# A transformer decoder on one core: level 1's output weights centred once, and the variance products of centred norms moved one step ahead

## The chip, the cores and the metric

The kernel runs on one core of a Trainium2 chip. Its time is the device time in microseconds (us) of that core, from the first to the last instruction and what lies around them. The kernel before took 4950.58 us (median of 3 runs, 4944.87 to 4964.6).

The engines: TensorE (PE; PEld is its weight load) multiplies matrices into PSUM, which has 8 banks of 128 x 512 float32; VectorE (DVE) and ScalarE (ACT) work element by element; GpSimd (POOL) does some sums and the indirect stores; SyncE (SP) issues most of the transfers. Each engine takes its instructions in program order and waits on semaphores.

## The reference, cut to what matters

A decoder with post-norm residuals over 32 sequences of 128 tokens with 128 features, in four levels. Each level is three parts, and every part is followed by a layer norm of the sum:

```
x = _layernorm(x + part(x))        # 12 times: L0 attn, xattn, ffn; L1 attn, xattn, ffn; ...
```

The part that the change is about is the attention of level 1, which is itself four layers deep:

```
for d in range(4):                                   # inside _L1_attn_ref
    y = y + self_attention(layer_norm(y, ln1_g[d], ln1_b[d]), Wq[d], Wk[d], Wv[d], Wo[d], bo[d])
    y = y + gelu(layer_norm(y, ln2_g[d], ln2_b[d]) @ W1[d] + b1[d]) @ W2[d] + b2[d]
```

(shortened, with the names of the reference). A layer norm takes the mean over the 128 features from its input, then the mean of the squares of what is left (the variance), and scales by the root of its inverse. If a sum's input x has mean 0 over the features, and the rows of the matrix and the bias that are added to it have mean 0 as well, the sum has mean 0 and the first step of the norm has nothing to do.

## The kernel before, in words

**Layout.** Features lie on the 128 partitions, tokens along the free axis. A group is 8 sequences; there are 4 groups. A group has two chains (c = 0 and 1) of 4 sequences, so a tile of a chain is 128 x 512 float32, one PSUM bank. `sequence` (line 162) lists the steps of a part for one group; `whole` (268) puts part 0 of groups 0 to 3 first, then level 0's experts, then part 1 of groups 0 to 3 (level 0's combine, all of level 1 up to its router), level 1's experts, and so on. `segments` (282) cuts the list into segments: the norms that come ahead of a stage, and the stage (mha, mlp, xattn, route, linear, experts).

**A norm.** On TensorE `centre` (741) multiplies a chain's tile by the matrix `center` (identity less 1/128) into a bank; ScalarE's `square` (1428) squares that bank into the tile `sq`; TensorE's `variance` (752) multiplies `sq` by `average`; ScalarE's `inverse_deviation` (1435) takes Ln and Exp; VectorE's `apply` (1786) scales. A norm marked `centred` has no centring product, and its square reads the input tile itself. In `sequence` the norms after level 0's and level 3's cross-attention, L1_0_ln1, L1_xattn_ln, L2_attn_ln, L2_ln1, L2_ffn_ln, L3_attn_ln and L3_ffn_ln1 are marked so; L1_1 to L1_3's ln1, the four ln2 and L1_attn_ln are not. For the marked ones, the weights ahead of them are centred once at the start (lines 587 to 600), as they lie in SBUF all the time. Level 1's Wo and W2 are not among these: they are streamed, for each group anew, by SyncE through four slots (`load_weights`, 2637).

**Order of the work.** Every engine walks the segments in the same way. A segment's norms and the head of its stage (`mha_head`, 772: q, k, v) form a `front`, one generator for each chain (1383 on TensorE, 1743 on ScalarE, 2489 on VectorE), with two steps for each norm. On TensorE the first step issues `centre` and the second `variance`; on ScalarE the square and the inverse; on VectorE nothing and the apply. Stages step through fronts by hand:

- The body of a stage takes the first two steps of chain 0's next front (`step(then)`). In `mha` (834) TensorE takes the first at t = 9 ahead of `attend` of the last tile and the second behind it, ahead of `output` of chain 1 (lines 968 to 988). In `keyed_mha` (990; L1_xattn, L2_a1, L2_a2, L3_ffn) it takes the first at the head of t = 9 (line 1116) and the second behind `attend`. In `mlp` (1202) it takes them behind the second and the fourth down-product of chain 1.
- `crossing` (319) takes the steps between two stages: where there are several norms, chain 1's and chain 0's in turn; then one step of chain 1; then, ahead of an mha, the head of chain 0 and the next step of chain 1; then the rest of chain 0's front. Chain 1's last steps are taken inside the next stage (`hooks`, `drained`; in `mlp` after the second up-product; in `xattn` and `route` after chain 0's first products).

**Fills.** `warm` (722) and `fill` (731) issue bf16 products of 512 columns whose results nobody reads, to keep TensorE busy in a wait. `centre` issues 3 for chain 1's first norm (`waiting`, 737), `variance` of a centred norm one more than that; `attend` issues 3 ahead of the last tile.

**Banks.** `Banks.take` (372) hands out banks in rings; taking one waits for whoever freed it last. The bank of a centring product is freed by the norm's apply.

**Transfers at the start.** SyncE's program loads x and the context of group 0, issues 36 transfers that zero the buffer `expert_rows`, loads the second context and x of groups 1 to 3 (lines 2682 to 2690), and then goes through the stream of weights (2699), each with a wait for its slot.

## Time and profile before

| | |
|---|---|
| time, median of 3 runs | 4950.58 us |
| all runs | 4964.6, 4944.87, 4950.58 us |
| profiled execution, its own time | 4961.5 us |
| its span (first to last instruction) | 4959.2 us |
| TensorE matmul busy | 4381.3 us (88%), 36517 instructions |
| VectorE busy | 2406.9 us (49%), 6528 |
| ScalarE busy | 2320.5 us (47%), 7413 |
| GpSimd busy | 535.4 us (11%), 623 |
| mean granted clock of TensorE | 0.952 of full speed |
| moved by DMA | 183.75 MB |

Busy time is what the profiler recorded between start and end of an engine's instructions; matmuls overlap at their ends, and the fills count as busy. The granted clock is what the throttle let TensorE have: 1.00 is 2.4 GHz, its other level is 1.2 GHz.

### The profile page before, as it was taken

To read this page: it belongs to the slowest core of one execution; us is meant where nothing else is said; L and a number is where in the kernel's file an instruction comes from. 1 tells how busy PE (TensorE), PEld (TensorE's weight loads), DVE (VectorE), ACT (ScalarE), POOL (GpSimd) and SP (SyncE) were. 2 spreads that over 40 slices of the span, in tenths; PEclk is the share of its full clock that TensorE was granted. 3 is DMA by queue.
4 is the path that set the end of the run, shared out by engine and by line. 5 is a ranking of instruction groups with operands and counts; after the bars stand their busy time and mean duration, and the time that the engine had idled before them with its cause. 6 is when DMAs were issued, how large, how long until landed. Compare 5 with 4: busy or idle time off the path is not lost.

```text
span 4959.2 us, 95405 instructions
## 1 busy us (share of the span) xinstructions
PE 4381.3 (88%) x36517; PEld 2539.9 (51%) x36517; DVE 2406.9 (49%) x6528; ACT 2320.5 (47%) x7413; POOL 535.4 (11%) x623
## 2 busy tenths in 40 slices
PE   7888998988998998997899888998889887998896
PEld 4444674454454454456554454454554454554592
DVE  5555225546546545544463555436553455536423
ACT  4555434444444444442354546445554546445342
POOL 0111340001001001005210001100020001100150
PEclk9989999999999999999899999999999999999897
DMA  5000460000000000005300000000000000000172
GB/s 198 11 11 11 118 183 16 14 8 26 14 8 26 14 8 16 9 3 169 95 14 14 9 6 10 24 14 1 6 24 14 10 6 10 10 2 1 47 227 79
DMA packets 107774, 183.75 MB, mean 37 GB/s; under 512 B 13344, under 2 KB 69408, under 8 KB 107200
## 3 DMA queue, kind: packets, MB, share of 16 engines
q1 hardware_dynamic: 92544, 147.51, 10.0%
q0 software_dynamic: 13632, 28.04, 1.6%
q8 instruction: 299, 4.90, 0.4%
q10 hardware_dynamic: 1152, 2.10, 0.1%
q14 instruction: 147, 1.20, 0.1%
HBM read 126.36 MB, written 51.23 MB: 36 GB/s over the span
## 4 chain that ended last, share of the span: by engine, by line
PE 68%; DVE 15%; ACT 8%; issue 4%; DMA 2%; POOL 1%; another core or an unknown queue 1%; SPq 0%; ACTq 0%; DVEq 0%; POOLq 0%
PE bank L727 6%; PE bank L886 6%; PE bank L760 4%; PE bank L903 3%; PE bank L1225 3%; PE bank L748 3%; PE bank L1325 3%; PE bank L1336 3%; PE bank L1207 3%; PE bank L807 3%; PE bank L1040 3%; PE bank L1024 3%; PE bank L734 2%; DVE rowmax L2030 2%; PE bank L872 2%
## 5 line engine op out<-in xcount | busy, mean ns | idle before, releaser
L1567 ACT ACTIVATE work<-bank,rowmax 128x128 f32<-128x128 f32 x2048 | 719.3, 391 | 205.0 <-DVE rowmax L2030 195.4
L727 PE MATMUL bank<-mask_causal,identb 128*128 128x512 bf16 x2103 | 570.6, 395 | 27.6 <-DVE qd L1872 8.7
L1567 ACT ACTIVATION_READ_ACCUMULATOR work<-bank,rowmax 128x1 f32 x2048 | 471.2, 230 | 0.4 <-issue 0.3
L2030 DVE TENSOR_REDUCE rowmax<-bank 128x4 f32<-128x512 f32 (+1 forms) x640 | 349.1, 579 | 241.0 <-PE bank L886 233.6
L903 PE MATMUL bank<-ident,work 128*128 128x128 f32 x2048 | 331.6, 292 | 109.4 <-DVE probsT L2096 86.7
L1910 DVE TENSOR_REDUCE rowmax<-bank 128x4 f32<-128x308 f32 (+1 forms) x512 | 275.6, 580 | 312.0 <-PE bank L1029 167.1
L1501 ACT ACTIVATE probsT<-bank 77x512 f32<-77x512 f32 (+1 forms) x512 | 276.9, 591 | 240.2 <-PE bank L1059 240.2
L903 PEld LDWEIGHTS bank<-ident,work 128*128 128x128 f32 x2048 | 251.0, 148 | 211.2 <-DVE probsT L2096 130.8
L727 PEld LDWEIGHTS bank<-mask_causal,identb 128*128 128x128 bf16 x2103 | 200.8, 101 | 272.7 <-issue 98.0
L1441 ACT ACTIVATE part<-bank,eps 128x512 f32<-128x512 f32 x232 | 157.8, 680 | 371.4 <-PE bank L760 367.5
L886 PE MATMUL bank<-km,q 32*128 32x512 f32 (+1 forms) x1280 | 312.9, 565 | 0.0
L2096 DVE COPY probsT<-bank 128x512 f32<-128x512 f32 (+1 forms) x544 | 291.8, 557 | 36.5 <-PE bank L903 34.2
L760 PE MATMUL bank<-sq,average 128*128 128x512 f32 x464 | 262.5, 653 | 29.3 <-ACT sq L1432 28.3
L2586 POOL COPY spread<-small 128x2 f32<-128x2 f32 x48 | 9.3, 194 | 2499.3 <-ACT spreadT L1669 2460.1
L1432 ACT ACTIVATE sq<-bank 128x512 f32<-128x512 f32 (+1 forms) x160 | 94.1, 588 | 357.5 <-PE bank L748 356.1
L734 PE MATMUL bank<-mask_causal,identb 128*128 128x512 bf16 x772 | 222.7, 399 | 40.2 <-DVE hn L1810 16.5
L2607 POOL DMA_INDIRECT pair_rows<-qd,dest x234 | 224.7, 960 | 254.8 <-DVE qd L2449 209.5
L942 PE MATMUL bank<-probsT,vm 128*32 128x128 f32 x4096 | 194.8, 285 | 46.0 <-DVE probsT L2096 21.1
L1325 PE MATMUL bank<-qd,slot 128*128 128x256 f32 x936 | 226.2, 385 | 0.8 <-issue 0.8
L1731 ACT ACTIVATE work<-bank,slot 128x256 f32<-128x256 f32 x312 | 133.3, 474 | 193.0 <-PE bank L1325 191.1
L942 PEld LDWEIGHTS bank<-probsT,vm 128*32 128x32 f32 x4096 | 133.2, 113 | 136.4 <-issue 105.0
L1336 PEld LDWEIGHTS bank<-slot,work 128*128 128x128 f32 x1560 | 192.2, 192 | 5.9
(357 smaller groups left out, 7934.5 us busy)
## 6 DMA issues: line engine op xcount, KB each, us to landing
slot<-in_w_L_ffn SPq DMA_DIRECT2D x78, 578.0 KB
slot<-in_w_stream SPq DMA_DIRECT2D x41, 512.0 KB
expert_rows<-slot SPq DMA_DIRECT2D x36, 516.0 KB, 6.4
slot<-in_w_L_ffn SPq DMA_DIRECT2D x39, 450.0 KB
qd<-expert_rows SPq DMA_DIRECT2D x117, 129.0 KB
back<-pair_rows SPq DMA_DIRECT2D x24, 512.0 KB, 4.3
slot<-in_w_stream SPq DMA_DIRECT2D x16, 256.0 KB
pair_rows<-qd,dest POOLq DMA_INDIRECT x234
```

Of the source, the lines that this page charges most:

```text
L727: nc.tensor.matmul(b[:], identb[:], mask["causal"][:].unsqueeze(1).to_broadcast([P, 4, P]), start=True, stop=True)
L734: nc.tensor.matmul(b[:], identb[:], mask["causal"][:].unsqueeze(1).to_broadcast([P, 4, P]), start=True, stop=True)
L760: nc.tensor.matmul(b[0:rows, 0:w], average[0:rows, 0:rows], B["sq"][c][0:rows, 0:w], start=True, stop=True).then_inc(*made("variance", (n, ...
L886: nc.tensor.matmul(banks.where(("scores", n, c, s, r))[:, 0:J * nk], B["q"][c][g32, s * P:(s + 1) * P], km[c][g32, s, 0:J, 0:nk], start=no ...
L903: ins = nc.tensor.transpose(b[0:nk, j * P:(j + 1) * P], probs[t % 2][:, r, j, 0:nk], ident[:])
L942: ins = nc.tensor.matmul(b[g32, 0:P], vals[c][0:nk, s, j, g32], pr[0:nk, r, j, :], start=(j == 0), stop=(j == J - 1))
L1325: nc.tensor.matmul(b[:, 0:ROW_BLOCK], E(st, k, w)[:, m * P:(m + 1) * P], src, start=True, stop=True).then_inc(*made(label, (n, k, m)))
L1336: ins = nc.tensor.matmul(cols(b, s), hid[k % 2][:, m, s * P:(s + 1) * P], w[:, m * P:(m + 1) * P], start=(m == 0), stop=(m == M - 1))
L1501: nc.scalar.activation(probsT[t % 2][0:nk, r, :, :], banks.where(("keyed", n, c, s, r))[0:nk, :] .rearrange("p (j t) -> p j t", j=4), ACT. ...
L1567: ins = nc.scalar.activation(out, raw, ACT.Exp, bias=top, accum_out=expsum[t % 2][:, 4 * r + j:4 * r + j + 1])
L2030: V.tensor_reduce(m[:, 4 * r:4 * r + J], banks.where(("scores", n, c, s, r))[:, 0:J * nk] .rearrange("p (j k) -> p j k", j=J), AX_X, ALU.m ...
L2096: ins = V.tensor_copy(out, raw)
```

## The change

Level 1's Wo and W2 (128 + 512 columns for each depth, here called outs) are loaded once at the start into the tiles `back`, which are free then, centred by VectorE inside the attention of level 0 (groups 0 and 1, at t = 4 and 5), and stored to a buffer `w_outs` in HBM. The streamed loads of level 1 take those columns from `w_outs`, so each such load becomes two. The biases bo and b2 are centred with the others at the start. The eight norms named above as not marked are marked `centred`. In TensorE's `front` a centred norm now issues its variance product in the first of its two steps and nothing in the second, except for chain 1 ahead of an mha; this holds for the norms that were already marked, too. In `keyed_mha` the first of the two steps for the next front moves back to the second, unless D is 32. The fills ahead of chain 1's ln2 variance are raised by 2, to 6.

The diff, without the lines that pass the new field along:

```
+OUT_COLS = 128 + 512
+OUTS = {}
@@ sequence
-            e = norm(n + "_ln1", y, e, "hn", g=n + "_ln1", centred=i == 0)
+            e = norm(n + "_ln1", y, e, "hn", g=n + "_ln1", centred=True)
-            e = norm(n + "_ln2", "y", e, "hn", g=n + "_ln2")
+            e = norm(n + "_ln2", "y", e, "hn", g=n + "_ln2", centred=True)
-        e = norm("L1_attn_ln", "u", e, X)
+        e = norm("L1_attn_ln", "u", e, X, centred=True)
@@ setup
+        centred_biases += [f"L1_{i}_{b}" for i in range(DEPTH) for b in ("bo", "b2")]
+        outs = [t[:].rearrange("p i s d -> p (i s d)")[:, 0:OUT_COLS] for t in back]
@@ TensorE, variance
                     if st["centred"]:
                         fill(b, waiting(c, i) + 1)
+                    if c and untagged(n)[0] in [f"L1_{d}_ln2" for d in range(DEPTH)]:
+                        fill(b, 2)
@@ TensorE, keyed_mha
-                        if t == GROUP + 1:
+                        if t == GROUP + 1 and D == 32:
                             step(then)
...
                         if t == GROUP + 1:
+                            if D != 32:
+                                step(then)
                             step(then)
@@ TensorE, front
+                def at_once(seg, c):
+                    return c == 0 or not seg["stage"] or seg["stage"]["kind"] != "mha"
...
                         centred_in, variance_in = norm_rings(seg, c, i)
+                        if st["centred"] and at_once(seg, c):
+                            variance(st, c, variance_in, i)
+                            yield
+                            yield
+                            continue
                         centre(st, c, centred_in, i)
@@ VectorE, mha
+                    def centre_outs(i):
+                        w = outs[i % 2].rearrange("p (m d) -> p m d", d=P)
+                        mean = lcol[0][:, 0:OUT_COLS // P]
+                        dve.wait_ge(*have(f"outs_loaded{i % 2}", i))
+                        link(V.tensor_reduce(mean, w, AX_X, ALU.add))
+                        link(V.tensor_scalar(mean, mean, 1.0 / P, None, ALU.mult))
+                        V.tensor_tensor(w, w, mean.unsqueeze(2).to_broadcast([P, OUT_COLS // P, P]), ALU.subtract
+                                        ).then_inc(*made("outs_centred", i))
+
                     for t in range(GROUP + 2):
+                        if n in (tagged("L0_attn", 0), tagged("L0_attn", 1)) and t in (4, 5):
+                            centre_outs(2 * st["group"] + t - 4)
                         if t < GROUP:
                             row_max(t)
@@ VectorE, list_blocks
+                    if st["shared"]:
+                        dve.wait_ge(*have("outs_kept0", DEPTH - 2))
@@ SyncE
+                    if p["outs"]:
+                        own, at = p["width"] - p["outs"][0], p["outs"][1]
+                        sp.dma_start(slots[p["slot"]][:, 0:own], src[:, 0:own] ...)
+                        sp.dma_start(slots[p["slot"]][:, own:p["width"]], io["w_outs"][:, at:at + p["outs"][0]] ...)
+                        return
...
+                def load_outs(i):
+                    if i >= 2:
+                        sp.wait_ge(*have(f"outs_kept{i % 2}", i - 2))
+                    for p in stream:
+                        if p["name"] in (tagged(f"L1_{i}", 0), tagged(f"L1_{i}_mlp", 0)):
+                            ...
+                            sp.dma_start(outs[i % 2][:, at:at + n], io["w_stream"][:, end - n:end] ...)
+                def keep_outs(i):
+                    sp.wait_ge(*have("outs_centred", i))
+                    sp.dma_start(io["w_outs"][:, i * OUT_COLS:(i + 1) * OUT_COLS], outs[i % 2] ...)
...
                 for g in range(1, GROUPS):
                     load(g)
+                load_outs(0)
+                load_outs(1)
+                keep_outs(0)
+                keep_outs(1)
+                load_outs(2)
+                load_outs(3)
+                keep_outs(2)
+                keep_outs(3)
...
+                    if p["name"] == tagged("L1_0", 0):
+                        for h in range(2):
+                            sp.wait_ge(*have(f"outs_kept{h}", DEPTH - 2 + h))
                     load_weights(i, p)
```

## Rows read from the trace of the kernel before

**Rows 1.** The page, the chain that ended last: shares of the span by engine.

```profile
PE 68%; DVE 15%; ACT 8%; issue 4%; DMA 2%; POOL 1%; another core or an unknown queue 1%; SPq 0%; ACTq 0%; DVEq 0%; POOLq 0%
```

**Rows 2.** Timeline, MLP to attention, group 1: start, duration, instruction [idle before <-releaser].

```profile
1269.00 0.75 DVE L2200 SCALAR_TENSOR_TENSOR y<-bank,small,y 128x512 f32<-128x512 f32 x1 [7.23 <-PE bank L1225]
1270.52 1.02 PE L748 MATMUL bank<-y,center 128*128 128x512 f32 x2
1271.38 1.88 PE L1225 MATMUL bank<-work,slot 128*128 128x512 f32 x4
1273.30 0.75 DVE L2200 SCALAR_TENSOR_TENSOR y<-bank,small,y 128x512 f32<-128x512 f32 x1 [3.54 <-PE bank L1225]
...
1275.53 0.75 DVE L1804 SCALAR_TENSOR_TENSOR hn<-bank,small,part 128x512 f32<-128x512 f32 x1 [1.49 <-ACT part L1444]
...
1276.86 1.93 PE L807 MATMUL bank<-hn,slot 128*64 128x512 f32 x4 [0.16 <-DVE hn L1810]
...
1278.72 1.12 PE L760 MATMUL bank<-sq,average 128*128 128x512 f32 x2
```

**Rows 3.** Timeline, attention to MLP, the same layer.

```profile
1249.69 0.27 PE L916 MATMUL bank<-ident,spread 128*64 128x128 f32 x1
...
1250.00 0.27 ACT L1590 ACTIVATE spreadT<-bank 64x128 f32<-64x128 f32 x1 [2.22 <-PE bank L916]
1250.66 0.81 PE L734 MATMUL bank<-mask_causal,identb 128*128 128x512 bf16 x3
...
1251.40 0.63 PE L942 MATMUL bank<-probsT,vm 128*32 128x128 f32 x8
...
1252.56 0.28 DVE L2120 TENSOR_TENSOR oL<-bank,spreadT 64x128 f32<-64x128 f32 x1
1253.18 1.02 PE L962 MATMUL bank<-oL,slot 128*128 128x512 f32 x2
...
1254.24 0.75 DVE L2130 SCALAR_TENSOR_TENSOR y<-bank,small,y 128x512 f32<-128x512 f32 x1 [1.39 <-PE bank L962]
...
1261.83 3.70 PE L1207 MATMUL bank<-hn,slot 128*128 128x512 f32 x8 [0.17 <-DVE hn L1810]
```

**Rows 4.** Busy by stretch: us, engines' busy time (x), PEclk, DMA share, GB/s.

```profile
1177.00:1181.00 4.00, 4.00 (x15) 1.86 (x13) 1.58 (x7) 0.87 (x2) 3.20 (x5) 0.60 0.15 50
1249.00:1262.00 13.00, 12.54 (x47) 5.39 (x46) 4.91 (x11) 5.60 (x9) 0.00 (x0) 1.00 0.07 20
```

**Rows 5.** Timeline, fills ahead of chain 1's centring at L1_3's ln2, group 0.

```profile
1021.78 0.82 PE L734 MATMUL bank<-mask_causal,identb 128*128 128x512 bf16 x3 [2.03 <-DVE hn L1810]
```

**Rows 6.** Timeline, from L2_attn into the norms behind it, group 0.

```profile
2511.56 0.63 ACT L1432 ACTIVATE sq<-u 128x512 f32<-128x512 f32 x1
2511.76 1.08 PE L942 MATMUL bank<-probsT,vm 128*32 128x128 f32 x32
...
2513.86 1.02 PE L962 MATMUL bank<-q,small 128*128 128x512 f32 x2
...
2515.71 0.63 ACT L1432 ACTIVATE sq<-u 128x512 f32<-128x512 f32 x1 [0.30 <-DVE u L2130]
...
2517.55 0.69 ACT L1441 ACTIVATE part<-bank,eps 128x512 f32<-128x512 f32 x1 [0.62 <-PE bank L760]
```

**Rows 7.** Timeline, chain 1's Ln behind L3_attn, group 0.

```profile
2892.80 0.69 ACT L1441 ACTIVATE part<-bank,eps 128x512 f32<-128x512 f32 x1 [2.18 <-PE bank L760]
```

**Rows 8.** Timeline of VectorE and SyncE; DMA to landing of the loads of x.

```profile
73.35 1.29 DVE L2030 TENSOR_REDUCE rowmax<-bank 128x4 f32<-128x512 f32 x2 [1.56 <-PE bank L886]
...
73.83 0.43 SPq L2649 DMA_DIRECT2D slot<-in_w_stream  x1
...
DMA to landing us min/median/max: 3.1/5.1/5.6
```

**Rows 9.** Timeline, attention to MLP, L1_0 of group 1: spread and up-products.

```profile
1178.04 0.42 PE L916 MATMUL bank<-ident,spread 128*64 128x128 f32 x1
...
1192.47 2.84 PE L1207 MATMUL bank<-hn,slot 128*128 128x512 f32 x6 [0.17 <-issue]
```

More of the change, by code:

```diff
@@ L98, in shared_pieces @@
                           (f"L1_{i}_Wo", 128)]
+        OUTS[f"L1_{i}"] = (128, i * OUT_COLS)
         out[f"L1_{i}_mlp"] = [(f"L1_{i}_W1", 512), (f"L1_{i}_W2", 512)]
+        OUTS[f"L1_{i}_mlp"] = (512, i * OUT_COLS + 128)
     for a in ("L2_a1", "L2_a2"):
@@ L122, in blocks_of @@
         for b in range(BLOCKS):
-            out.append(dict(name=f"{name}_b{b}", group=None, entries=[], column=0, width=width, block=(name, b),
+            out.append(dict(name=f"{name}_b{b}", group=None, entries=[], column=0, width=width, block=(name, b), outs=None,
                             freed=[("rows", (name, b))]))
@@ L2648, in load_weights @@
                         src = io["w_stream"][:, p["column"]:p["column"] + p["width"]]
+                    if p["outs"]:
+                        own, at = p["width"] - p["outs"][0], p["outs"][1]
+                        sp.dma_start(slots[p["slot"]][:, 0:own], src[:, 0:own]
+                                     ).then_inc(*made(f"weights{p['slot']}", p["name"] + "_in", 16))
+                        sp.dma_start(slots[p["slot"]][:, own:p["width"]], io["w_outs"][:, at:at + p["outs"][0]]
+                                     ).then_inc(*made(f"weights{p['slot']}", p["name"], 16))
+                        return
                     sp.dma_start(slots[p["slot"]][:, 0:p["width"]], src
                                  ).then_inc(*made(f"weights{p['slot']}", p["name"], 16))
+                def load_outs(i):
[3 more added lines that the diff above has]
+                        if p["name"] in (tagged(f"L1_{i}", 0), tagged(f"L1_{i}_mlp", 0)):
+                            n, at = p["outs"][0], p["outs"][1] - i * OUT_COLS
+                            end = p["column"] + p["width"]
+                            sp.dma_start(outs[i % 2][:, at:at + n], io["w_stream"][:, end - n:end]
+                                         ).then_inc(*made(f"outs_loaded{i % 2}", i if at else ("o", i), 16))
+                def keep_outs(i):
+                    sp.wait_ge(*have("outs_centred", i))
+                    sp.dma_start(io["w_outs"][:, i * OUT_COLS:(i + 1) * OUT_COLS], outs[i % 2]
+                                 ).then_inc(*made(f"outs_kept{i % 2}", i, 16))
                 def load_rows(name, k):
@@ L2889, in program @@
         io["expert_rows"] = nc.dram_tensor("expert_rows", (ROWS, ROW), F32, kind="Internal").ap()
+        io["w_outs"] = nc.dram_tensor("w_outs", (P, DEPTH * OUT_COLS), F32, kind="Internal").ap()
         io["kept"] = nc.dram_tensor("kept", (P, BATCH * P), F32, kind="Internal").ap()
```

2 lines of the change are left out of this document (1 added, 1 removed).

## The prediction, as it was made before the result

> **What bounds the kernel now.** I read the page first, then the timeline where the edited norms stand, then the DMA and clock views. The page's chain of waits [rows 1] gives TensorE two thirds of the span: nearly everything runs through its queue in program order, so a change of that order counts. Level 1 has 16 layers (4 depths, 4 groups), each with two norms per chain; the change removes their centring product and moves the variance product.
>
> **Units.** Behind a centring product the next one starts 0.86 us later (1270.52 to 1271.38) [rows 2]: that is what a float32 product of 512 columns costs in the queue. Its result starts the next engine 1.06 after its own start (1253.18 to 1254.24) [rows 3]. Three fills take 0.74 with their handover, so a fill is 0.22. A square takes 0.63 and is usable 0.67 after its start, a residual 0.75.
>
> **Attention to MLP (ln2), 16 times.** Before, TensorE at t = 9 does: turn the spread (1249.69), centre chain 0, three fills, attend (1251.40), variance 0, output(1) (1253.18), centre 1, four up-products with variance 1 among them, a warm of four, and up(1) at 1261.83 [rows 3]. It is busy 12.54 of 13 us there [rows 4]: the crossing is bound by TensorE, not by a wait. After, variance 0 stands in the first step, ahead of attend, and waits for a square that ScalarE starts after its spread copy (1250.00 + 0.27): square 1250.30, variance 0 at 1250.97, free at 1251.83. The three fills, meant for a wait that is now over, still stand ahead of attend: it starts at 1252.56, 1.16 late. VectorE's context ends 1.44 after attend's start (1252.56 + 0.28 before), so output(1) starts at 1254.06, 0.88 late. Then chain 1 gains: residual 1255.12 to 1255.87, square at once, variance 1 at 1256.58 with its six fills hidden in that wait. But all four up(0) products now stand behind it: 1257.44 + 4 x 0.86 + warm 0.86 = 1261.74, against 1261.83. What goes away is TensorE's work (two products); waits of about 2.0 us (0.94 for the square, 0.66 for the context, 0.37 for the second square) take its place. Gain **0.1** a layer. In two of the 16 layers the fills before centre 1 also waited 2.03 us until chain 0's norm gave up its bank [rows 5]; the centring bank is gone, and about 1.4 of it comes back. Sum: 14 x 0.1 + 2 x 1.5 = **-4.4**.
>
> **MLP to attention (ln1), 12 times.** Variance 0 now stands where centring stood, between chain 1's second and third down-products. Its square is ready: residual 0 ends at 1269.75 [rows 2], square by 1270.42, one fill from 1270.52, variance 0 at 1270.75. The third down-product starts at 1271.61, 0.23 late, residual 1 at 1273.53. VectorE applies norm 0 behind residual 1, from 1274.20 (in before 1275.53), and q, k follow 1.33 later: 1275.53 for 1276.86. Then four fills (0.86) stand between k and variance 1, on the path: 1278.15 for 1278.72. Gain 0.55: **-6.6**. At the entry of the cross-attention (4 times) the residual has a second addition, so VectorE reaches norm 0 later and the same sum gives 0; one of the four has a bank wait of the kind of rows 5, worth about **-3.7**.
>
> **Norms ahead of a router (8 times).** The keyed attentions' first step moves to where the second was, so chain 0's variance stays in its place. Chain 1's goes ahead of the logits; ScalarE takes chain 0's rows before it inverts chain 1 in either order. Between 0 and four fills (0.86); I take 0.25: **-2.0**.
>
> **Level 2's first crossing, 4 times, the largest loss.** After L2_attn three norms follow, two already centred. (a) Variance 0 now waits ahead of attend: square 2511.56 + 0.67 = 2512.23 [rows 6], + 0.86 + 0.74: attend at 2513.83 for 2511.76; output(1) 1.5 later at 2515.3 for 2513.86. +1.45. (b) The step order makes chain 0's *second* norm pass chain 1's *first*: its variance waits for a square that ScalarE runs after chain 1's square. Square 1 at 2517.16 (2515.71 + 1.45), the other done by 2518.40, variance 2518.42 to 2519.28, then chain 1's four fills 0.86, its variance at 2520.2, its Ln at 2521.2 for 2517.55. ScalarE does chain 1's Ln and Exp before chain 0's second, which the path needs: **+3.65** each, **+14.6**. The same exchange of places in the entry of level 1 for groups 1 to 3 costs a square and a product less 0.15: 1.35 each, **+4.1**.
>
> **L3_attn, 4 times.** Step (a) again, by my estimate 2.2 us on output(1). Chain 1's variance comes in ahead of the whole cross-attention head; before, its Ln was at 2892.80 behind head, scores and four fills [rows 7]. ScalarE still copies chain 0's values first, and those move back by 2.2 + 0.86. Net Ln(1) some 1.05 later, between -1 and +2.2: **+4.2**.
>
> **Centring the weights once.** VectorE waits for the first weights ahead of the row maxima of t = 4 in L0_attn of group 0, at 73.35 [rows 8]. SyncE issues that load behind 36 zeroing transfers and the loads of x; the first issue after those is at 73.83. Landing takes 3.1 to 5.6 us; with the queue full I take the long end: 79.7. Two 640-column operations (at most 640/512 of 0.75, 0.94 each) and a small one: 2.0. Row maxima at 81.7: **+8.4**, nothing else hides it, as ScalarE waits for those maxima. The other three centrings find their weights and the 1.56 us idle ahead of the maxima [rows 8]: 0.45 each, 1.3 together. **+9.7**, between 6.9 and 12. SyncE waits between its loads and stores, ahead of the shared weights and contexts, but those are due hundreds of us later: nothing. The 32 loads split in two cost 0.4 us of SyncE each, two layers ahead of use: nothing; uncovered, 13.
>
> **Sum.** -4.4 - 6.6 - 3.7 - 2.0 + 14.6 + 4.1 + 4.2 + 9.7 = **+15.9**. The profiled execution took 4961.5 us (span and 2.3 around it), 10.9 above the median of the three runs; 4977.4 in its terms, on the median **4966.5**. About 0.5%, 25 us, is what a measurement of this kernel can tell from no change; the sum lies inside it.
>
> **Rivals.**
> *Clock (slower).* The waits that replace TensorE's work in the 16 ln2 crossings drop its clock. For it: where the granted clock was 0.60 of full speed [rows 4], between 1.2 and 2.4 GHz, the same crossing took 14.43 us from spread to up(1) [rows 9] against 12.14 [rows 3], 2.29 more. Against it: the new waits are under 1 us each, six fills stand in the longest. If it happened in all 16: + 37, 5003; from four crossings on it decides the sign beyond 0.5%. The Trainium skill (TensorE: Matmul & The Clock Gate, "A second HAM failure mode") has TensorE fall and rise between its two levels where it idles briefly between groups of products. By that rule this rival holds; the trace bears it out only in crossings that follow longer waits, so it gets the smaller chance.
> *Full gain (faster).* Each of the 32 crossings returns its centring product and handover, 1.1 us, because the early variance is hidden: -35. With the losses in level 2 at half and the load's 9.7, -14: 4937. For more than 0.5% the exchange in level 2 must cost nothing as well: 4925. Against it: rows 3 and 4, a queue already full.
> *The load is not late*, having been issued early enough: -8.4, 4958. Against it: the order in SyncE's queue.
> *The change doesn't do what it says:* the centred copy might reach the slots too late. Slots are loaded two layers ahead; 0.03.
>
> **Numbers.** Chance of the forecast (4940 to 4975) 0.6 with the load's rival inside it; clock, or larger losses in level 2, 0.3; full gain beyond 0.5% 0.1. These are the chances of within 0.5%, slower and faster. Lower end: every ln2 crossing 1.1 better (-16) and level 2 at half (-11) give 4939. Upper end: the clock in eight crossings (+18) and the load's upper bound (+2.3) give 4987; I put 4990.
>
> **What would show it.** Right: the row maxima of t = 4 near 81 us; attend about 1.2 us later after the spread in level 1 and 2 us in L2_attn; up(1) unmoved, 12 us after the spread; q, k of ln1 1.3 us nearer to the down-products; chain 1's Ln in L2's crossing 3.6 us later. Wrong: up(1) 1 us or more nearer to the spread; the granted clock below full in level 1's crossings; chain 1's variance ahead of chain 0's second in L2.

## The result, and the profile after

The changed kernel takes 4995.38 us (median of 11 runs, 4976.81 to 5024.52), the kernel before 4950.58 (11 runs): a ratio of 1.009, with a 95% interval of 1.0066 to 1.0115. That is 45 us slower (33 to 57), against a forecast of 16 slower; the time lies 5 us above the upper end of the range, and the sign is the one of the forecast's sum, but its size is not. The profiled execution has a span of 4991.5 us, 32.3 more than before's.

The chain of waits of the changed kernel, from its page, as shares by engine:

```profile
PE 67%; DVE 15%; ACT 8%; issue 4%; DMA 2%; SPq 2%; POOL 1%; another core or an unknown queue 1%; DVEq 0%; POOLq 0%; ACTq 0%
```

Against [rows 1] one entry is new: SPq, SyncE's queue, rose from 0% to 2%. The chain now passes through the transfers queued ahead of the output weights. The timeline of the start says the same (columns as in rows 2; TensorE's start, then VectorE and SyncE around the first centring):

```profile
14.24 5.68 PE L628 MATMUL bank<-small,center 128*128 128x1 f32 x26 [2.80 <-DVE small L601]
24.68 11.21 PE L733 MATMUL bank<-mask_causal,identb 128*128 128x512 bf16 x44 [3.91 <-PEq L533]
35.73 3.60 PE L815 MATMUL bank<-x,small 128*128 128x512 f32 x8
...
77.91 1.94 SPq L2698 DMA_DIRECT2D back<-in_w_stream  x4
83.30 0.82 DVE L2159 TENSOR_REDUCE lcol<-back 128x5 f32<-128x640 f32 x1 [7.67 <-DMA back<-in_w_stream]
...
84.36 0.83 DVE L2161 TENSOR_TENSOR back<-back,lcol 128x640 f32<-128x640 f32 x1
85.11 1.28 DVE L2049 TENSOR_REDUCE rowmax<-bank 128x4 f32<-128x512 f32 x2
```

The row maxima of t = 4 start at 85.11 for 73.35 [rows 8]. Of these 11.76 us, 7.9 are the load with its centring (forecast 8.4). The other 3.85 were there before the first attention began: the first line has 26 rows of TensorE (two for each product), where before had 10, because the eight further biases named in the diff are centred there as well (in the kernel before, the product on x starts at 31.88, here at 35.73).

The crossing from attention to MLP of level 1, the same layer as [rows 3], TensorE's timeline:

```profile
1256.24 0.27 PE L924 MATMUL bank<-ident,spread 128*64 128x128 f32 x1
1256.35 0.38 PE L740 MATMUL bank<-mask_causal,identb 128*128 128x512 bf16 x1
1257.40 1.12 PE L768 MATMUL bank<-sq,average 128*128 128x512 f32 x2 [0.66 <-ACT sq L1451]
1258.36 0.81 PE L740 MATMUL bank<-mask_causal,identb 128*128 128x512 bf16 x3
1259.10 0.63 PE L950 MATMUL bank<-probsT,vm 128*32 128x128 f32 x8
...
1260.69 1.10 PE L970 MATMUL bank<-oL,slot 128*128 128x512 f32 x2 [0.71 <-DVE oL L2139]
1261.63 1.46 PE L740 MATMUL bank<-mask_causal,identb 128*128 128x512 bf16 x6
1263.29 1.13 PE L768 MATMUL bank<-sq,average 128*128 128x512 f32 x2 [0.21 <-ACT sq L1451]
...
1268.55 3.60 PE L1217 MATMUL bank<-hn,slot 128*128 128x512 f32 x8
```

Behind the spread, attend starts after 2.86 us (1.71 before: 1.15 late, forecast 1.16), output(1) after 4.45 (3.49: 0.96 late, forecast 0.88), up(1) after 12.31 (12.14: 0.17 late, forecast 0.1 early). The new waits are in brackets: 0.66, 0.71, 0.21. From MLP to attention, the layer of [rows 2]:

```profile
1275.62 0.75 DVE L2230 SCALAR_TENSOR_TENSOR y<-bank,small,y 128x512 f32<-128x512 f32 x1 [8.50 <-PE bank L1235]
1277.35 1.02 PE L768 MATMUL bank<-sq,average 128*128 128x512 f32 x2
1278.21 1.88 PE L1235 MATMUL bank<-work,slot 128*128 128x512 f32 x4
...
1282.12 1.93 PE L815 MATMUL bank<-hn,slot 128*64 128x512 f32 x4
...
1284.86 1.02 PE L768 MATMUL bank<-sq,average 128*128 128x512 f32 x2
```

From chain 0's residual, q follows after 6.50 for 7.86 (forecast 6.53), chain 1's variance after 9.24 for 9.72 (forecast 9.15): a gain of 0.48.

Behind L2_attn and L3_attn of group 0 (answering [rows 6, 7]), TensorE and ScalarE:

```profile
2535.55 0.63 ACT L1451 ACTIVATE sq<-u 128x512 f32<-128x512 f32 x1
...
2539.52 1.10 PE L970 MATMUL bank<-q,small 128*128 128x512 f32 x2 [0.51 <-DVE q L2141]
...
2542.72 1.12 PE L768 MATMUL bank<-sq,average 128*128 128x512 f32 x2 [1.67 <-ACT sq L1451]
2544.55 1.02 PE L768 MATMUL bank<-sq,average 128*128 128x512 f32 x2
2545.61 0.69 ACT L1460 ACTIVATE part<-bank,eps 128x512 f32<-128x512 f32 x1 [2.94 <-PE bank L768]
...
2911.95 1.10 PE L970 MATMUL bank<-q,small 128*128 128x512 f32 x2 [1.68 <-DVE q L2132]
2919.52 0.67 ACT L1460 ACTIVATE part<-bank,eps 128x512 f32<-128x512 f32 x1
2921.63 1.39 PE L1171 MATMUL bank<-x,small 128*128 128x512 f32 x2 [1.60 <-DVE x L1814]
```

Chain 0's second variance (2542.72) stands ahead of chain 1's first (2544.55). Chain 1's Ln comes 10.06 us after chain 0's square for 5.99 before: 4.07 late (forecast 3.65). In L3's crossing output(1) is 2.4 late against the last spread, chain 1's Ln and second head 1.9 (forecast 1.05).

So in each place that the working looked at closely, the order did about what it said. What it had no term for stands in the rows of the clock (columns as in rows 4). First the two stretches behind the waits of L3's crossing, in the changed kernel:

```profile
2907.00:2922.00 15.00, 10.60 (x70) 5.67 (x71) 5.13 (x11) 5.04 (x11) 0.00 (x0) 1.00 0.00 1
2922.00:2937.00 15.00, 14.61 (x59) 9.68 (x58) 5.37 (x11) 4.54 (x10) 0.00 (x0) 0.66 0.00 0
```

After waits of 1.04, 1.68, 0.64 and 1.60 us the granted clock falls to its lower level, 1.2 for 2.4 GHz, and 10.2 us pass at half clock. The crossing takes 51.95 us for 46.30 between the row maxima on both sides; the order accounts for 1.9 of these 5.65.

To separate the two everywhere, four profiles of each kernel were laid side by side, segment by segment between the row maxima that stand on both sides of a crossing (the further three of each kernel are among the experiments). Sums of a class, mean of the four after less mean of the four before, in us; the third column takes off 0.40 us for each us at half clock (the slope with which the same segment's time follows its half-clock time among profiles of one kernel):

```
class (segments)                     time   at half clock   less the clock   forecast
start to the first row maximum (1)   +3.7        0.0             +3.7           none
L0_attn of group 0, the load (2)     +8.9       +6.8             +6.2           +9.7
level 1, ln1 and ln2 (12)            -6.4       +3.3             -7.7  \
into the cross-attention (4)         -4.6       -3.6             -3.2  /       -14.7
entries to level 1 (3)               +8.5      +12.1             +3.6           +3.1
cross-attentions of level 1 (4)      +3.5       +8.7              0.0            0
behind L2_attn (4)                  +20.1      +11.2            +15.6          +14.6
behind L3_attn (4)                  +11.0      +11.9             +6.2           +4.2
into L3's router (3)                 -5.8       -6.8             -3.1           -1.0
all else                             -3.6       -6.5             -1.0            0
sum                                 +35.3      +37.0            +20.5          +15.9
```

(The forecast of 3.1 is the 4.1 of the exchange less 1.0 for the routers of level 1, which lie in the same segments.) The profiles' 35 us lie inside the timed 33 to 57. Of them 20.5 are order and setup, and at this price 14.8 the clock. The price of 0.40 is a mean: in the segment of the load it is nearer 0.28 (66.5 and 66.7 us with 6.8 at half clock, 69.5 with 17.1 in profiles of the changed kernel), since part of the stretch was a wait.

Four profiles of each kernel are a small sample for the clock's part: the half-clock time of one kernel differs by 50 to 70 us between them, and 8.7 of the 37 us, the line of the cross-attentions, come mostly from a single stretch (see again). The record also holds span and mean granted clock of every execution. The 21 of the changed kernel have a mean clock of 0.9509; twice what is missing to 1, times the span, is 491 us at half clock. The 67 of the kernel before have 0.9564, 431 us. The difference is 60 us, with 15 as its two standard errors. At 0.40 that makes 24 of the 46.5 us between the mean spans, and leaves 23 for order and setup: the clock is about half of the loss.

### The profile page after: what moved, and what is told of

It reads as the page before. It is cut to its first block, busy times and chain, and to the rows that moved or that the text cites. A ratio compares the mean times of both kernels' runs of the same rounds, so it can differ in the third digit from the quotient of the medians.

```text
span 4991.5 us, 95359 instructions
## 1 busy us (share of the span) xinstructions
PE 4356.8 (87%) x36501; PEld 2538.3 (51%) x36501; DVE 2413.0 (48%) x6548; ACT 2326.5 (47%) x7413; POOL 535.6 (11%) x623
## 4 chain that ended last, share of the span: by engine, by line
PE 67%; DVE 15%; ACT 8%; issue 4%; DMA 2%; SPq 2%; POOL 1%; another core or an unknown queue 1%; DVEq 0%; POOLq 0%; ACTq 0%
PE bank L733 6%; PE bank L894 5%; PE bank L768 5%; PE bank L911 3%; PE bank L1217 3%; PE bank L1235 3%; PE bank L1335 3%; PE bank L740 3%; PE bank L1346 3%; PE bank L1048 3%; PE bank L815 3%; PE bank L1032 2%; DVE rowmax L2049 2%; PE bank L880 2%; PE bank L754 2%
## 5 line engine op out<-in xcount | busy, mean ns | idle before, releaser
L733 PE MATMUL bank<-mask_causal,identb 128*128 128x512 bf16 x2103 | 568.9, 394 | 28.9 <-DVE qd L1891 8.7
L740 PE MATMUL bank<-mask_causal,identb 128*128 128x512 bf16 x868 | 252.8, 402 | 36.4 <-DVE hn L1829 12.4
L1346 PE MATMUL bank<-slot,work 128*128 128x128 f32 x1560 | 192.6, 275 | 0.0
```

Of the source, the lines that this page charges most:

```text
L733: nc.tensor.matmul(b[:], identb[:], mask["causal"][:].unsqueeze(1).to_broadcast([P, 4, P]), start=True, stop=True)
L740: nc.tensor.matmul(b[:], identb[:], mask["causal"][:].unsqueeze(1).to_broadcast([P, 4, P]), start=True, stop=True)
L1346: ins = nc.tensor.matmul(cols(b, s), hid[k % 2][:, m, s * P:(s + 1) * P], w[:, m * P:(m + 1) * P], start=(m == 0), stop=(m == M - 1))
```

## The experiments

All ratios are to the kernel before, timed on the same chip beside each.

**again**: the changed kernel without an edit. The first profile had one stretch that no other had (TensorE busy all the time at half clock):

```profile
2190.00:2200.00 10.00, 10.00 (x139) 7.92 (x133) 2.51 (x8) 2.91 (x7) 0.00 (x0) 0.50 0.02 4
2210.00:2220.00 10.00, 10.00 (x149) 7.84 (x145) 2.40 (x8) 3.92 (x10) 0.00 (x0) 0.50 0.01 2
```

> The changed kernel once more. In its first profile one stretch of 44.4 us at half the full clock stood in the cross-attention of group 3 (from 2188 us), and that attention took 18 us more than before; groups 0 to 2 had none. Theory 'chance': such a stretch comes from the single execution, so here group 3's cross-attention is at full clock apart from at most 7 us, and the span falls by about 18 us to near 4973. Theory 'order': the new order causes it, so a stretch of over 20 us at half clock stands again at that place and the span stays near 4991. In both the row maxima of t = 4 in the first attention start near 85 us, 11.8 later than before.

Measured: ratio 1.0098 (1.0066 to 1.013), span 4980.9. The same place in this profile:

```profile
2190.00:2200.00 10.00, 9.49 (x234) 7.49 (x232) 4.10 (x14) 5.80 (x14) 0.00 (x0) 1.00 0.01 2
2200.00:2210.00 10.00, 9.49 (x238) 7.42 (x232) 4.57 (x14) 5.50 (x14) 0.00 (x0) 1.00 0.01 3
```

Full clock, and 234 products for 139 in 10 us. The stretch belonged to one execution; it cost that profile 18.4 us, and none of the other seventeen profiles has it, so it is not put down to the change. The span fell by 10.6, not 18, since other stretches came in. The ratio stayed.

**early_outs**: the load ahead of the zeroing.

```diff
                 load(0)
+                load_outs(0)
+                load_outs(1)
                 load_context(0)
                 for i in range(ZEROING):
...
-                load_outs(0)
-                load_outs(1)
                 keep_outs(0)
```

> The first two pairs of output weights are loaded ahead of the 36 zeroing transfers and of the later loads of x; all else is the changed kernel. Theory 'place in SyncE's queue': VectorE no longer waits (7.67 us idle ahead of the first centring in the changed kernel), the row maxima of t = 4 start near 77.3 instead of 85.1 (before's 73.35 plus 3.85 that the start is late already plus at most 2 for the centring itself: 77.3 to 79.2), so 6 to 8 us are returned against the changed kernel. Rival 'the transfer itself': the two loads take their time wherever they are issued, and delay the loads of x behind them: under 2 us returned, or the first products of the first attention start later than 35.73.

Measured: 4976.8 us, 1.0069 (1.0043 to 1.0096), 15 us less than again. VectorE's timeline:

```profile
75.89 0.81 DVE L2159 TENSOR_REDUCE lcol<-back 128x5 f32<-128x640 f32 x1
...
76.94 0.82 DVE L2161 TENSOR_TENSOR back<-back,lcol 128x640 f32<-128x640 f32 x1
77.68 2.67 DVE L2049 TENSOR_REDUCE rowmax<-bank 128x4 f32<-128x512 f32 x4
```

No wait is left, and the row maxima stand at 77.68: before's 73.35 and the late start's 4.2. The centring's own 1.8 us cost next to nothing (0.1), as the row maxima of t = 4 had 1.56 us of idle time ahead of them [rows 8]. The place in SyncE's queue was the cause.

**l1_only**: the early variance in level 1's norms alone; elsewhere the order of before.

```diff
+                    names = [untagged(t["name"])[0] for t in seg["norms"]]
+                    if not all(n.startswith("L1_") and n != "L1_xattn_ln" for n in names):
+                        return False
                     return c == 0 or not seg["stage"] or seg["stage"]["kind"] != "mha"
...
-                        if t == GROUP + 1 and D == 32:
+                        if t == GROUP + 1:
                             step(then)
...
-                            if D != 32:
-                                step(then)
                             step(then)
```

> The early variance stays in the norms of level 1 (ln1, ln2, L1_attn_ln); in segments with two or three norms, ahead of routers and after the keyed attentions the order of before stands again. Theory 'step exchange' (the recorded sum): 21 us come back against the changed kernel (14.6 + 4.1 + 4.2 - 2.0): some 4 us in each of the four crossings after L2_attn, 1.4 in each of the entries to level 1 in groups 1 to 3, about 1 in each after L3_attn. Rival 'clock': these crossings differ between the two profiles only where the stretches at half clock differ; then the segments after L2_attn take within 1 us of the changed kernel's once their clock is equal, and the time does not move.

Measured: 4954.25 us, 1.0018 (0.9992 to 1.0045): 37 us below again, more than the 21 expected. Behind L2_attn of group 0 the crossing takes 42.84 us as before (42.81), behind L3_attn 46.30 (46.30). Between the layers of level 1 the gain of 0.52 to 0.74 stays, apart from the third layer of group 0 (0.03, as in the changed kernel). Step exchange stands, and it takes stretches at half clock with it: the twelve executions have 457 us of them in the mean, the six of again 486. That is where more came back than the order's 21.

**no_order**: the centred weights, but every variance where it was.

```diff
-                    return c == 0 or not seg["stage"] or seg["stage"]["kind"] != "mha"
+                    return False
...
-                    if c and untagged(n)[0] in [f"L1_{d}_ln2" for d in range(DEPTH)]:
-                        fill(b, 2)
```

(the steps of the keyed attentions as in l1_only)

> The output weights are centred and the centring products of level 1 are gone, but every variance stays in its norm's second step as before (and the two extra fills ahead of ln2's second variance are left out). Theory 'TensorE's queue bounds the crossing': each of the 32 crossings of level 1 gives back its centring product, 0.6 to 1.1 us, 20 to 35 us in all, less 11.8 for the setup: 8 to 23 us below before, and 30 or more below the changed kernel. Rival 'the early variance is what gives the gain': without it the pair of norms of a layer gains no more than the 0.6 us that the changed kernel shows, and the time is near before plus 2.

Measured: 4981.67 us, 1.0087 (1.0053 to 1.0121). By the ratio that is 43 us slower than before, of which the setup is 11.8. Both theories missed: with 128 rows of centring gone from TensorE, level 1 became slower. TensorE's timeline in ln2 of one layer:

```profile
895.96 1.02 PE L968 MATMUL bank<-oL,slot 128*128 128x512 f32 x2
899.05 2.70 PE L1213 MATMUL bank<-hn,slot 128*128 128x512 f32 x4 [2.07 <-issue]
```

The clock behind it, by stretch (columns as in rows 4):

```profile
900.00:905.00 5.00, 5.00 (x11) 2.03 (x10) 0.00 (x0) 0.54 (x1) 0.00 (x0) 0.66 0.00 0
```

Where centring chain 1 had kept TensorE at work it now waits 2.07 us for chain 0's norm (the row names no releaser; VectorE ends that norm at 898.96), and the clock falls for 3.4 us. Take the nine segments from one layer to the next that are at full clock in every profile of the kernel before (three in group 0, the last two of the other groups; the inner layers from here on): six of them have that stretch and cost 1.7 to 2.0 us more than before, three do not and cost 0.2.

**no_order_fed**: no_order with filling products in that wait.

```diff
-                    pe.wait_ge(*input_of(st["after"], 0))
-                    up(0, 0)
+                    up(0, 0, 8 if n.startswith("L1_") else 0)
...
+                        fill(b, fills)
+                        if c == 0 and m == 0:
+                            pe.wait_ge(*input_of(st["after"], 0))
```

> no_order with 8 filling products (1.7 us) ahead of the first up-product in level 1, where TensorE otherwise waits 2.07 us for chain 0's norm. In no_order the layers whose granted clock stayed full cost 0.2 us more than before, those in which it fell to half for 3.4 us cost 1.9. Theory 'the centring products held the clock': half-clock stretches vanish from the layers of level 1, each costs 0.0 to 0.4 more than before, and some 18 us of no_order's 36 come back. Rival 'the wait itself is the loss': each layer still costs 1.9 at full clock and the time stays within 5 us of no_order's.

Measured: 4953.96 us, 1.0031 (1.0014 to 1.0048): by the ratios 28 us came back, more than the 18 expected, and what is left, 15, is little more than the setup. No stretch at half clock is left in the nine inner layers, and each costs 0.0 to 0.7 more than before; in the mean of the executions the time at half clock is 436 us, for 493 in no_order. What the removed products had done was hold the clock.

**first_only**: only a segment's first norm is early.

```diff
-                        if st["centred"] and at_once(seg, c):
+                        if st["centred"] and i == 0 and at_once(seg, c):
```

> The changed kernel, but only a segment's first norm has its variance early; second norms go back to their own steps, so chain 0's second variance no longer passes chain 1's first. Theory 'two causes' (recorded: 1.45 for the wait ahead of attend, 2.2 more for the exchange): the crossing after L2_attn in group 0 takes 1.5 to 1.7 us more than before instead of 4.1, the crossing after L3_attn is as in the changed kernel (chain 1's second head 1.9 late). Rival 'the wait ahead of attend is all of it': still 3.5 to 4.1 there. Rival 'clock': the crossings after L2_attn and L3_attn in groups 1 to 3 keep 5 to 8 us of loss by stretches at half clock, and the whole time stays within 5 us of the changed kernel's; by the first theory it falls by 10 (4 x 2.5) or more.

Measured: 4966.76 us, 1.0032 (1.0017 to 1.0046), about 30 us below the changed kernel. ScalarE behind L2_attn, group 0:

```profile
2524.74 0.63 ACT L1451 ACTIVATE sq<-u 128x512 f32<-128x512 f32 x1
...
2530.64 0.63 ACT L1451 ACTIVATE sq<-u 128x512 f32<-128x512 f32 x1 [2.70 <-DVE u L2149]
2531.23 0.63 ACT L1451 ACTIVATE sq<-x 128x512 f32<-128x512 f32 x1
2532.48 0.69 ACT L1460 ACTIVATE part<-bank,eps 128x512 f32<-128x512 f32 x1 [0.62 <-PE bank L768]
```

Chain 1's Ln comes 7.74 us behind chain 0's square, for 5.99 before and 10.06 in the changed kernel: the wait ahead of attend is 1.75 of the loss (forecast 1.45), the exchange 2.32 (forecast 2.2). The crossings behind L3_attn, which have one norm, stay as in the changed kernel (50.40, 50.31, 55.74, 49.86 us).

The entries to level 1 show how the exchange and the clock hang together. TensorE's q of chain 0 at the entry of group 1, in the changed kernel:

```profile
1139.45 2.58 PE L815 MATMUL bank<-hn,slot 128*64 128x512 f32 x4 [2.91 <-DVE hn L1829]
```

and in first_only:

```profile
1143.44 1.93 PE L815 MATMUL bank<-hn,slot 128*64 128x512 f32 x4 [1.67 <-DVE hn L1829]
```

Before, the wait was 1.67 as well. Behind the longer one 3.4 us pass at half clock (q itself takes 2.58 for 1.93). All four profiles of the changed kernel have 13.7 us or more at half clock in this segment, those of before 6.8 to 10.2, first_only 10.2.

**fed**: the changed kernel with fills in its new waits.

```diff
+                        if c == 0:
+                            fill(b, dict(L2_attn_ln=4, L3_attn_ln=4, L2_ln1=6).get(untagged(n)[0], 0))
...
+                        if c and untagged(n)[0] == "L3_attn":
+                            fill(b, 6)
                         pe.wait_ge(*have("context", (n, c, PER - 1)))
...
+                    if c and untagged(n)[0] == "L3_xattn":
+                        fill(b, 6)
...
+                    if c == 0 and untagged(n)[0] == "L2_a1_lnx":
+                        fill(b, 8)
```

> The changed kernel with filling products in waits that its order leaves on TensorE in level 2 and 3: 4 more ahead of the first variance after L2_attn and L3_attn, 6 ahead of L3_attn's output(1) (wait 1.68), 6 ahead of L2_ln1's variance (wait 1.67), 8 ahead of the next centring (wait 3.55), 6 ahead of the cross-attention's second head (wait 1.60). Theory 'the rest of the loss is clock': half-clock time in the eight crossings after L2_attn and L3_attn falls (78 us in the first profile of the changed kernel), the one after L3_attn in group 0 costs 1.9 more than before instead of 5.65, and 10 to 30 us come back. Rival 'program order': the crossings cost the same, 4.1 and 5.6, or more by the fills' 0.2 us each where a wait was short, and the time stays within 5 us of the changed kernel's or rises.

Measured: 4973.43 us, 1.0077 (1.006 to 1.0094); the interval meets the changed kernel's, so the time alone settles little. The rows and the clock do. TensorE's timeline, the fills ahead of output(1) and the second head, group 0:

```profile
2915.15 1.47 PE L740 MATMUL bank<-mask_causal,identb 128*128 128x512 bf16 x6 [1.60 <-DVE q L2140]
...
2926.07 1.12 PE L1179 MATMUL bank<-x,small 128*128 128x512 f32 x2 [0.30 <-DVE x L1822]
```

The clock there, by stretch:

```profile
2919.00:2929.00 10.00, 9.70 (x47) 5.56 (x47) 3.67 (x6) 2.84 (x8) 0.00 (x0) 1.00 0.00 0
```

All four crossings behind L3_attn run at full clock (0 us for 37.5 in the first profile), and group 0's takes 49.31 us: 3.0 more than before, not 5.65. It is not 1.9 because the six fills ahead of output(1) themselves waited 1.60 us for the bank that the context gives back and then stood on the path. Behind L2_attn half clock fell from 41 us to 24. In the mean its six executions have 436 us at half clock, and the kernel before, timed beside them, 425: the clock is nearly given back, and the kernel is still 34 us slower by the means. That is the order, the setup and what the fills themselves cost on the path. Clock and order each cost a part, by this experiment.

**before_again, before_3, before_4, after_3, after_4**: both kernels without an edit, for the table above.

> The kernel before once more, for a second profile of it. Its first profiled execution took 4961.5 us, 11 to 16 above the medians of its timed runs, and held 476.5 us at half clock. Theory 'chance': that execution held more stretches at half clock than the kernel usually has, above all in the crossings at 2600, 3283, 3430, 3849 and 4550 us, where l1_only with the same order shows 15 us less; here the span is 4940 to 4950 and the half-clock total 440 to 460 us, and every segment agrees within 0.2 us where the half-clock time agrees. Theory 'the profile is representative': span within 4 us of 4959 and a total within 10 us of 476.

> The kernel before, a third profile: span 4935 to 4962, less 0.40 us for each us at half clock within 4 us of 4770 (4959.2 - 0.40 x 476.5 = 4768.6; 4939.9 - 0.40 x 423.2 = 4770.6).

> As before_3; the mean of the four profiles at half clock is 420 to 475 us.

> The changed kernel once more, a third profile. Segments of equal half-clock time have been equal within 0.2 us in every profile so far, and 1 us at half clock has cost 0.40 us. Theory 'order plus clock': the span is 4970 to 4995, and less 0.40 us for each us at half clock it agrees within 4 us with the first two (4991.5 - 0.40 x 494.5 = 4793.7; 4980.9 - 0.40 x 456.1 = 4798.5). Rival: a residue of 10 us or more that neither explains.

> As after_3. The mean half-clock time of four profiles against four of the kernel before gives the clock's share: 10 us (25 us more at half clock by two profiles of each) by the theory, 18 if all of the timed 45 us that the order's 27 leave is clock, none by the rival.

```
             span      at half clock   span less 0.40 of it
before       4959.2       476.5          4768.6
before_again 4939.9       423.2          4770.6
before_3     4944.6       428.9          4773.0
before_4     4948.7       452.4          4767.7
changed      4991.5       494.5          4793.7
again        4980.9       456.1          4798.5
after_3      4964.4       452.5          4783.4
after_4      4996.7       524.1          4787.1
```

The profile on which the prediction rests had the most half-clock time of its four: its 31 us above the mean, at 0.40, are 12.5, about the 10.9 that it stood above the median. Of the kernel before, the right column agrees within 5.3 us, as expected; of the changed kernel only within 15, where 4 were expected. The largest piece is not the clock's price: the segment with the experts of level 1 took 218.1 us in one profile and 211.0 in another, with 30.7 us at half clock in both, and its cause was not looked for. The mean half-clock time is 445.2 before and 481.8 after (each counts some 2.5 us that lie behind the last instruction).

**best_a**: l1_only, the early load, and fewer warming products at the start to take in the biases.

```diff
-                warm(40)
+                warm(24)
```

> l1_only with the first output weights loaded ahead of the zeroing, and 24 instead of 40 warming products ahead of the first attention (3.6 us), which the 16 products for the eight further biases had pushed 3.85 us late. Theory: from l1_only's +9 the load's 7.8 to 9 and the start's 3.6 come off, leaving the level-1 crossings' gain of some 0.55 for each of 12 layers and 4.8 once: 5 to 10 us below before (4935 to 4940). Rival 'the warming products hold the clock': with 16 fewer the first products run at half clock, the row maxima of t = 0 start no earlier than 40.6 and nothing comes off for them.

Measured: 4938.27 us, 0.9983 (0.9966 to 1.0). The product on x starts at 32.18 (31.88 before), the first row maxima 0.30 late for 3.85: the biases' price is gone, and nothing fell in clock there.

**best_b**: best_a without the fills at two places in level 1.

```diff
-                            fill(b, 1 if D == 32 else 3)
+                            fill(b, 1 if D == 32 else 0 if st["linear"] else 3)
...
-                    if st["centred"]:
+                    if st["centred"] and not (c and untagged(n)[0] in [f"L1_{d}_ln1" for d in range(1, DEPTH)]):
                         fill(b, waiting(c, i) + 1)
```

> best_a without the three filling products ahead of attend(7) in level 1's attentions and without the four ahead of chain 1's variance in ln1 of layers 1 to 3. Theory 'TensorE's queue bounds both crossings': up(1) comes 0.65 us sooner behind the spread in 16 layers and chain 1's norm 0.86 sooner in 12: 10 + 10 = 20 us below best_a, at full clock. Rival 'clock': without these fills the granted clock falls to half in level 1's crossings (none of the 16 shows that so far), each costing 2.3 us: 15 us or more above best_a. Rival 'the waits end on VectorE': the fills only cover a wait for the context and for the keys, and under 5 us come off.

Measured: 4908.92 us, 0.9916 (0.99 to 0.9933): faster than either kernel, about 33 us below best_a by the ratios. TensorE's ln2 crossing:

```profile
868.71 0.27 PE L924 MATMUL bank<-ident,spread 128*64 128x128 f32 x1
...
869.86 1.12 PE L768 MATMUL bank<-sq,average 128*128 128x512 f32 x2 [0.66 <-ACT sq L1452]
870.92 0.63 PE L950 MATMUL bank<-probsT,vm 128*32 128x128 f32 x8
...
880.37 3.60 PE L1215 MATMUL bank<-hn,slot 128*128 128x512 f32 x8
```

Up(1) comes 11.66 us behind the spread, 0.65 sooner than in the changed kernel, and a layer takes 2.0 us less than before, with the clock full in the inner layers. The fills ahead of attend had outlived their wait.

**before_trim**: the kernel before with the same cuts (ahead of attend, and of chain 1's centring in ln1).

```diff
-                            fill(b, 1 if D == 32 else 3)
+                            fill(b, 1 if D == 32 else 0 if st["linear"] else 3)
...
-                    fill(b, waiting(c, i))
+                    if not (c and untagged(n)[0] in [f"L1_{d}_ln1" for d in range(1, DEPTH)]):
+                        fill(b, waiting(c, i))
```

> The kernel before with best_b's cuts alone: no filling products ahead of attend(7) in level 1's attentions, none ahead of chain 1's centring in ln1 of layers 1 to 3. Theory 'the cuts pay by themselves': 0.65 a layer for ln2 and 0.65 for ln1, 15 to 20 us below before at full clock, so best_b's gain is the cuts', not the centred weights'. Rival 'the cuts need the early variance': chain 1's part of the norms ends on VectorE or ScalarE in the order of before, under 5 us come off. In the best_b profile a layer of level 1 takes 2.0 us less than before, in best_a 0.55.

Measured: 4933.31 us, 0.9982 (0.9966 to 0.9998), 9 us below before by the ratio, where 15 to 20 were expected; a layer takes 0.65 us less than before, half of what was expected. The cuts alone are not best_b's gain: the centred weights with the early variance bring another 1.3 us a layer.

**best_c**: best_b with fills ahead of the second head behind L3_attn (8) and of L2_a1's first centring (8).

```diff
+                    if c and untagged(n)[0] == "L3_xattn":
+                        fill(b, 8)
...
+                    if c == 0 and untagged(n)[0] == "L2_a1_lnx":
+                        fill(b, 8)
```

> best_b with 8 filling products ahead of the cross-attention's second head at level 3 (wait 2.17 us) and 8 ahead of L2_a1's first centring (wait 2.32). Theory 'clock': the 10.2 us at half clock that stand behind that wait in three of four groups go, 3.8 us each, and those after L2_attn shrink: 10 us below best_b. Rival: the clock falls for other reasons or the fills come late, within 4 us of best_b.

Measured: 4907.92 us, 0.994 (0.9919 to 0.9961), no better than best_b in time. In its profile the four crossings behind L3_attn have no half-clock time (20 us in best_b's) and the span is 4899.2 for 4921.7. That it is faster than best_b is not shown.

## Why the prediction was wrong, by its own steps

- **Attention to MLP, MLP to attention.** Right in mechanism: the late attend, the late output(1), the earlier q and k, each within 0.1 us; only up(1), forecast 0.1 early, came 0.17 late. The pair of norms gives 0.4 to 0.7 in eight of the nine inner layers and next to nothing in the third of group 0, the forecast 0.65. The sum for level 1 was -14.7, measured -11.0: in groups 1 and 3 the last layer's crossing into the cross-attention cost 0.4 to 0.9 at full clock, where the forecast had nothing; what is late there was not tried.
- **Level 2's first crossing.** Right, in both parts: 4.07 for 3.65, split by first_only into 1.75 and 2.32.
- **L3_attn.** Mis-sized: 1.9 us on the second head for 1.05, inside the bounds that it stated.
- **Centring the weights once.** The load's 8.4 was 7.9, for the reason given. The three later centrings, forecast at 1.3, cost nothing. **Omitted**: the eight biases that join the centring at the start, eight products and eight copies on the path of the first attention, 3.7 us in the mean. The line stood in the diff, and the working priced the weights only.
- **The clock rival.** This is the step that failed. It was placed in the 16 ln2 crossings, and there the clock held: the new waits are 0.66, 0.71 and 0.21 us with products between them, and four profiles of nine inner layers (36 pairs of norms) hold one stretch of 3.4 us. The forecast let the clock go at that. But step (a), the early variance ahead of attend, makes waits of 0.5 to 1.7 us, several behind one another, at L2_attn and L3_attn, and the exchange lengthens one from 1.67 to 2.91 us at the entries to level 1. There half clock rose by 11.2, 11.9 and 12.1 us. The sum had the clock at nothing. In its place the profiles have 37 us more at half clock, 14.8 of their 35.3 us, and the executions on record 60 us more, 24 of 46.5. The rest, 20.5 and 23, is 5 to 7 above the forecast's 15.9, and 3.7 of that are the biases. The Trainium skill (TensorE: Matmul & The Clock Gate, "A second HAM failure mode") tells of a kernel in which short idle times between groups of products, often repeated, made the clock fall and rise and cost throughput. By that rule the rival belonged wherever the change makes short waits in a row. The trace agrees behind L2_attn and L3_attn (11.2 and 11.9 us more at half clock) and not in ln2 of the changed kernel (3.4 us in 36 pairs).
- **Full gain; the load is not late; the change doesn't do what it says.** None of these came about. best_b comes near the first one's price in the level-1 layers (2.0 a pair), but only once the fills that had lost their wait were gone.

What stays open: the executions on record have 60 us more at half clock, the eight profiles 37, so where some of it stands is not known. That the clock falls behind these waits is shown by the runs that fill or remove them (no_order_fed, fed, first_only); how long a wait or how many in a row it takes was not worked out.

## What to carry to other kernels

Price a change on TensorE's queue twice: once by its order, and once by the waits that it opens, in every crossing that it touches and not only in the one that it is meant for, since a product that is removed may have been what held the clock. When a wait is moved, move or cut the fills that were written for it: here those alone were worth 1.4 us a layer, more than the change itself. And read a diff's setup lines as closely as its loops; a list that grows by eight names was 3.7 us on the path of the first result.

## What the runs showed of the hardware that was not expected

- Removing work from the busiest engine cost time: no_order was 43 us slower than before by its ratio, 11.8 of them setup, and 28 came back when products that compute nothing were put into the wait (no_order_fed).
- One execution ran 44.4 us at half clock with TensorE busy throughout (10.00 of 10 us), from 2188 us on, some 2 us behind a wait of 0.77 us; in seventeen other profiles no stretch at half clock is above 21 us, apart from the last 110 us of the span, where TensorE waits; and its cause was not found.
- In nine of ten comparisons of a segment between two profiles of one kernel with the same half-clock time there, its length is the same within 0.2 us. Of the spread of the span over four profiles, 0.40 us for each us at half clock accounts for 14 of 19 us in the kernel before and for about half of 32 in the changed one.
